# A graph-attention kernel: ScalarE makes the negative mask in the odd steps of every group

## The diff under test

In the odd steps of the first group ScalarE already made the negative mask, right after the sign of that step, as Relu of the sign with scale -1. Now it does so in the odd steps of all 32 groups, and VectorE makes only the positive mask there. The semaphore `neg_ready` is counted over all groups, and TensorE's products of every odd step wait for it as well as for `masks_ready`.

```diff
                 wait(act, masks_ready, n - NB + 1)
-                if isinstance(g, int) and g == 0:
-                    wait(act, neg_ready, r * len(ACT_NEG) + len([k for k in ACT_NEG if k <= s - NB]))
+                wait(act, neg_ready, (r * NG + g) * len(ACT_NEG) + len([k for k in ACT_NEG if k <= s - NB]))
                 nc.scalar.activation(act_carrier[:, s:s + 1], ident16[:, 0:1], ACT.Copy)
...
-                if isinstance(g, int) and g == 0 and s in ACT_NEG:
+                if s in ACT_NEG:
                     act.wait_ge(step_out, n + 1)
                     wait(act, step_summed, n - NB + 1)
                     nc.scalar.activation(negm[s % NB], sign[s % NB], ACT.Relu, scale=-1.0).then_inc(neg_ready, 1)
...
-                act.wait_ge(neg_ready, (r + 1) * len(ACT_NEG))
                 with act.Fori(1, NG) as g:
...
                 last = nc.vector.tensor_scalar(posm[s % NB], sign[s % NB], 0.0, None, ALU.max)
-                if not (isinstance(g, int) and g == 0 and s in ACT_NEG):
+                if s not in ACT_NEG:
                     last = nc.vector.tensor_scalar(negm[s % NB], sign[s % NB], -1.0, 0.0, ALU.mult, ALU.max)
...
                     pe.wait_ge(wlow_ready, r * 2 * NX + 2 * (s * ST // XT + 1))
-                    if s in ACT_NEG:
-                        pe.wait_ge(neg_ready, r * len(ACT_NEG) + ACT_NEG.index(s) + 1)
+                if s in ACT_NEG:
+                    pe.wait_ge(neg_ready, (r * NG + g) * len(ACT_NEG) + ACT_NEG.index(s) + 1)
                 pe.wait_ge(masks_ready, n + 1)
```

## The computation

```python
h = jnp.maximum(_layernorm(x, axis=-1), 0.0)
Wh = h @ W.T
s1, s2 = Wh @ a1, Wh @ a2
e = jax.nn.leaky_relu(s1[:, None] + s2[None, :], negative_slope=0.2)
e = jnp.where(adj == 0, -1e9, e)
x = x + jax.nn.softmax(e, axis=1) @ Wh
```

## Where the time went without the edit

| | |
|---|---|
| time, median of 3 runs (lowest to highest) | 1205.82 us (1204.08 to 1207.62) |
| span of the profiled execution | 1202.6 us |
| TensorE matmul busy | 1091.6 us, 91% |
| VectorE busy | 1135.7 us, 94% |
| ScalarE busy | 593.1 us, 49% |
| GpSimd busy | 264.3 us, 22% |

### Profiler output for the unedited kernel

One profiled execution on the slowest core, in us unless ns is written; L12 is line 12 of the kernel. 1 busy time (PEld: TensorE's weight loads), 2 busy tenths in 40 slices (PEclk: granted clock), 3 DMA queues, 4 the chain that ended last, 5 costly groups with the idle time before them and its releaser, 6 DMA issues.

```text
span 1202.6 us, 27862 instructions
## 1 busy us (share of the span) xinstructions
PE 1091.6 (91%) x10517; PEld 958.5 (80%) x10517; DVE 1135.7 (94%) x1703; ACT 593.1 (49%) x752; POOL 264.3 (22%) x204
## 2 busy tenths in 40 slices
PE   3554669999999999999999999999999999999997
PEld 2543458888888888888888888888888888888886
DVE  3975999999999999999999999999999999999994
ACT  3555455445455445545445544544554454554452
POOL 2535641111111111111111111111111111111112
PEclk8797789999999999999999999999999999999999
DMA  8120358888888888888888888888888888888870
GB/s 281 36 79 28 117 167 263 261 260 262 254 264 262 264 278 260 256 274 261 257 259 256 268 258 257 277 263 262 268 262 260 263 258 255 264 261 266 277 226 16
DMA packets 83269, 281.38 MB, mean 234 GB/s; under 512 B 5296, under 2 KB 17712, under 8 KB 83248
## 3 DMA queue, kind: packets, MB, share of 16 engines
q1 hardware_dynamic: 74000, 272.71, 72.1%
q10 hardware_dynamic: 9216, 8.39, 2.0%
q0 software_dynamic: 32, 0.00, 0.0%
HBM read 276.89 MB, written 4.19 MB: 234 GB/s over the span
## 4 chain that ended last, share of the span: by engine, by line
issue 79%; POOL 10%; DVE 7%; PE 2%; POOLq 1%; DMA 1%; ACT 0%; SPq 0%; DVEq 0%; ACTq 0%
POOL shared L350 4%; POOL shared L361 3%; DVE shared L555 2%; POOL shared L353 2%; DVE shared L635 1%; DVE shared L644 1%; DVE w L533 1%; PE acc L746 1%; DVE wh L526 1%; DMA w<-in_x_dram 1%; PE turned L755 1%; DVE w L502 0%; POOL w L331 0%; PE acc L786 0%; POOL w L323 0%
## 5 line engine op out<-in xcount | busy, mean ns | idle before, releaser
L805 PE MATMUL acc<-w,shared 128*128 128x258 f16 x8192 | 966.6, 275 | 34.4 <-DVE shared L653 20.0
L805 PEld LDWEIGHTS acc<-w,shared 128*128 128x128 f16 x8192 | 791.7, 98 | 155.1 <-ACT shared L444 21.3
L555 DVE SCALAR_TENSOR_TENSOR shared<-s2row,s_now,adj_sb 128x1024 fp8e5<-128x1024 f32 x512 | 681.9, 1370 | 0.1
L431 ACT ACTIVATE act_carrier<-ident 128x1 f32<-128x1 bf16 x256 | 51.4, 201 | 469.8 <-PE turned L766 465.9
L433 ACT ACTIVATE shared<-turned 128x2048 bf16<-128x2048 fp8e5 x128 | 238.2, 1861 | 0.0
L433 ACT ACTIVATE sign<-turned 128x2048 bf16<-128x2048 fp8e5 x128 | 237.9, 1859 | 0.0
L350 POOL TENSOR_TENSOR shared<-shared 128x258 f32<-128x258 f32 x32 | 51.1, 1596 | 638.4 <-DVE shared L653 638.4
L766 PE MATMUL turned<-ident,shared 128*128 128x128 bf16 x2048 | 155.5, 219 | 12.3 <-DVE shared L555 10.7
L766 PEld LDWEIGHTS turned<-ident,shared 128*128 128x128 bf16 x2048 | 134.6, 97 | 21.7 <-DVE shared L555 12.4
L646 DVE TENSOR_SCALAR shared<-sign 128x2048 f16<-128x2048 bf16 x124 | 101.1, 815 | 0.0
L644 DVE TENSOR_SCALAR shared<-sign 128x2048 f16<-128x2048 bf16 x128 | 92.8, 725 | 2.7 <-PE acc L805 2.7
(11 more groups left out here) (93 smaller groups left out, 322.4 us busy)
## 6 DMA issues: line engine op xcount, KB each, us to landing
adj_sb<-in_adj_dram SPq DMA_DIRECT2D x256, 1024.0 KB, 5.7
w<-in_x_dram SPq DMA_DIRECT2D x8, 512.0 KB, 8.5
old<-in_x_dram ACTq DMA_DIRECT2D x32, 128.0 KB, 3.2
out_dram<-shared ACTq DMA_DIRECT2D x32, 128.0 KB, 1.7
w<-in_L_gnn_W_dram SPq DMA_DIRECT2D x1, 64.0 KB, 1.9
a_sb<-in_L_gnn_a_dram POOLq DMA_DIRECT2D x1, 1.0 KB, 6.5
```

What stands on the lines that cost most here:

```text
L431: nc.scalar.activation(act_carrier[:, s:s + 1], ident16[:, 0:1], ACT.Copy)
L555: last = nc.vector.scalar_tensor_tensor(out=edge[s % NE][:, i * ACOLS:(i + 1) * ACOLS], in0=s2row[:, s * ACOLS:(s + 1) * ACOLS], scalar=s1 ...
L805: last = nc.tensor.matmul(acc[:, 2 * i + m, 0:2 * F1], mask[b][:, o:o + P], w16[:, s * ST + t, m, :, :], start=(s == 0 and t == 0), stop=( ...
```

## Expected

The prediction took TensorE to set the pace after the first stage. It added 2.1 us at each of 31 group changes, together 65 us, with nothing won back by VectorE's relief, for 1271 us, range 1258 to 1282 us.

## On the chip

Slower: a run takes 7.7% more time than it did.

The changed kernel took 1297.72 us (median of four runs, 1294.32 to 1300.75) against 1204.95 us for the kernel before: the ratio is 1.0765, with a 95% interval of 1.0738 to 1.0791, so it is 92.8 us slower. The profiled execution has a span of 1298.9 us.

What follows compares the result with a forecast made beforehand.

Steps and rivals of the forecast that it cites:

- TensorE sets the pace and has no idle time inside a group: Inside a group, TensorE does not wait for VectorE's masks, so taking 101.1 us of busy time from VectorE buys nothing.
- ScalarE has room for the masks in the middle of a group: Mid-group, ScalarE has about 2 us idle per step, so the masks of 1.91 us fit.
- The mask delays the sums: At 31 group changes, step 1's mask runs before the sums; first products start 2.1 us later, together 65 us.
- Together 65 us: Over 31 group changes, 2.1 us more for TensorE each, together 65 us; forecast 1271 us, upper bound 1282 us.
- The other side: At group changes, mask early, VectorE's sums sooner, 0.59 us stop gone: 18 us, so 1187 us; faster by over 0.3%: 0.03.

## Looking back

### Why the prediction was right in direction and too low in size

The main cause of the 92.8 us is the order of ScalarE's work at the change of a group. The new mask of step 1 can't start before the last products of the group before are done, and it stands ahead of the sums that the next products wait for. With only those sums put ahead of the mask, and every mask still on ScalarE, the kernel took 1184.67 us instead of 1297.72 us.

- *TensorE sets the pace and has no idle time inside a group, so VectorE's relief buys nothing there.* Right. The blocks of transposes still follow each other every 4.02 us inside a group of the kernel after, with VectorE 63.7 us less busy.
- *ScalarE has room for the masks in the middle of a group.* Right. With ScalarE making only step 1's mask, the time stayed at 1294.73 us; the masks of steps 3, 5 and 7 cost nothing that the runs can tell.
- *The mask delays the sums, and TensorE starts 2.1 us later at each of 31 group changes, 65 us.* The mechanism was right, and the term nearly so: at 30 changes the stop grew from 0.59 to 2.71 us, 2.12 us a time, and at the first, where the kernel before already stopped for 2.22 us, by 0.49 us; that makes 64.1 us. With the stop filled by matmuls whose result nobody reads, the kernel was 62.9 us slower than before.
- *Together 65 us, hence 1271 us and at most 1282 us.* This is the step that failed. The sum took it for granted that the products behind a longer stop run as fast as before. They did not: behind 16 of the 31 stops the same 32 products took 5.38 us instead of 3.74 us, with the granted clock at its lower level, 1.2 GHz, for a part of that time. Sixteen such blocks make 26.2 us, a term that the sum left out altogether; with it the two terms make 90.3 of the 92.8 us. With TensorE kept busy through the stop and its first products starting no sooner, the clock stayed at 1.00 and the kernel took 1269.14 us, 28.6 us less; that is within 2 us of the forecast of 1271 us, which was in effect one for a full clock.
- *The other side: a lighter VectorE reaches the sums sooner, the old stop of 0.59 us vanishes, and the time is 1187 us.* It did not happen in the changed kernel, because the sums come late from ScalarE there. With the sums put ahead of the mask, which is another way there, it did: no stop before the first products, and 1184.67 us.

The profile before held a hint at the missing term. Its page gives TensorE's busy share and its granted clock in 40 slices of the span, as digits in tenths:

```profile
PE   3554669999999999999999999999999999999997
PEclk8797789999999999999999999999999999999999
```

In the first six slices, where TensorE was busy for 30 to 70% of the time, the clock was below 0.9 in all but one; once TensorE was busy throughout, it was at 0.9 or more. A change that puts stops into the second kind of stretch had to be asked what the clock does there.

The Trainium skill describes a related case in "TensorE: Matmul & The Clock Gate", section "HAM oscillation — how this bites in real kernels": a kernel whose blocks of matmuls stand apart by waits falls back to the lower clock in the waits, and the next block starts slow. The trace of the changed kernel agrees in that the slow products are those behind a stop, 5.38 us against 3.74 us. It differs in two points, and there the measurement decides: only 16 of the 31 stops had this effect, and the clock fell not in the stop but 0.5 to 1.3 us into the products behind it.

### What to carry to other kernels

When work moves to an engine with spare time, look at the one place where that engine's queue feeds the bottleneck, and at what the moved instruction itself waits for: an instruction that waits late holds up everything behind it, and here 1.91 us of work per group in the wrong place cost 92.8 us, while the same work one place later gave a gain of 21.6 us. When TensorE gets a longer stop, price it twice: the stop itself, and the matmuls behind it, which may run at the lower clock. Where a stop can't be removed, unused matmuls that fit into it can be cheaper than idling: here they took 28.6 us off, while the products started no sooner.

### What the runs showed of the hardware that was not expected

Stops of 2.71 us, one in each group of about 35 us, were enough to bring TensorE's clock to the lower level behind 16 of 31 of them; stops of 0.59 us, one in about 33 us, never did. TensorE was busy for 32.29 of 35 us both in a group that kept the full clock and in one that did not. In all 16 cases the clock was still full when the products started again, and fell to 1.2 GHz 0.5 to 1.3 us later, while TensorE was working without a pause. With the idle part cut to 0.48 us by 40 matmuls of no use, the low stretches behind the stops were gone. What decides which of the stops is followed by the lower clock was not tested.
